# fp32 token rows transposed tile by tile on TensorE, and the causal mask as a ScalarE copy with a GpSimd selection

**Profiler page.** How to read it: one execution, slowest core, us unless ns; L and a number is a source line. 1 busy time by engine, 2 the same in 40 slices (tenths; PEclk the granted TensorE clock), 3 DMA queues, 4 the chain that set the end, 5 groups by cost and what they waited for, 6 DMA issues and landing times.

```text
span 652.6 us, 14709 instructions
## 1 busy us (share of the span) xinstructions
PE 542.7 (83%) x4299; PEld 443.5 (68%) x4300; DVE 430.1 (66%) x809; ACT 280.9 (43%) x582; POOL 395.8 (61%) x415
## 2 busy tenths in 40 slices
PE   0668889788979898841399999999999999999882
PEld 0246677667767776731288888888888888887661
DVE  3789899999999999457055555555555555555431
ACT  3426556365656473530143333334444433334340
POOL 1322345758576675666218777776777777787542
PEclk9878989879898898775599999999999999999997
DMA  8200614171625152424514544444444444443422
GB/s 241 87 2 0 194 61 159 41 222 60 213 77 188 56 180 74 163 97 138 141 19 65 61 57 64 65 65 63 65 60 64 61 61 64 65 60 47 61 29 23
DMA packets 80653, 57.32 MB, mean 88 GB/s; under 512 B 50914, under 2 KB 75106, under 8 KB 80610
## 3 DMA queue, kind: packets, MB, share of 16 engines
q1 hardware_dynamic: 67316, 38.97, 22.8%
q0 software_dynamic: 13296, 17.83, 16.6%
HBM read 22.79 MB, written 24.68 MB: 73 GB/s over the span
## 4 chain that ended last, share of the span: by engine, by line
PE 55%; DVE 28%; issue 6%; DMA 4%; ACT 3%; SPq 2%; POOL 1%; DVEq 0%; POOLq 0%; ACTq 0%
PE ps L550 29%; PE ps L564 14%; DVE ff L757 6%; PE ps L386 3%; DVE wes L835 3%; DVE st L712 2%; PE ps L560 2%; DVE onehot L808 2%; DVE ff L725 2%; DVE xr L844 2%; DVE qt L752 1%; DMA out<-x2T,xT 1%; DVE qq L746 1%; PE ps L379 1%; DMA qt<-wqkv 1%
## 5 line engine op out<-in xcount | busy, mean ns | idle before, releaser
L550 PE MATMUL ps<-rows,wes 128*128 128x256 f16 (+1 forms) x1872 | 203.3, 266 | 21.0 <-DMA rows<-dispatched_rows 19.7
L550 PEld LDWEIGHTS ps<-rows,wes 128*128 x1872 | 174.3, 98 | 45.6 <-issue 22.8
L1082 POOL DMA_INDIRECT out<-x2T,xT x71 | 114.9, 1618 | 91.5 <-DVE x2T L985 72.3
L1020 POOL DMA_INDIRECT dispatched_rows<-rows,dest x64 | 71.7, 1120 | 26.9 <-issue 24.4
L694 ACT ACTIVATE kk<-ps,b1s 128x256 f32<-128x256 f32 (+1 forms) x80 | 36.2, 453 | 95.5 <-PE ps L550 95.4
L694 ACT ACTIVATE qq<-ps,b1s 128x256 f32<-128x256 f32 (+1 forms) x76 | 34.8, 457 | 92.4 <-PE ps L550 92.3
L972 DVE TENSOR_SCALAR ff<-ff 128x1024 f32<-128x1024 f32 (+1 forms) x20 | 14.2, 710 | 89.1 <-ACT ff L696 89.1
L1071 POOL TENSOR_TENSOR wrow<-xT,pt 128x2 f32<-128x2 f32 (+1 forms) x39 | 56.4, 1447 | 9.7 <-DMA xT<-dispatched_rows 9.7
L972 DVE TENSOR_SCALAR at<-at 128x1024 f32<-128x1024 f32 (+1 forms) x19 | 13.2, 693 | 68.0 <-ACT at L696 68.0
L386 PE MATMUL ps<-xT,wp 128*128 128x512 f16 x192 | 48.2, 405 | 9.5 <-ACT kk L632 5.1
L564 PE MATMUL ps<-wes,ots 128*128 x432 | 53.4, 273 | 0.0
(11 more groups left out here) (146 smaller groups left out, 1013.7 us busy)
## 6 DMA issues: line engine op xcount, KB each, us to landing
wst<-we SPq DMA_DIRECT2D x24, 512.0 KB, 3.8
xs<-x SPq DMA_DIRECT2D x8, 512.0 KB, 4.7
xr<-x SPq DMA_DIRECT2D x8, 512.0 KB, 4.2
out<-xr SPq DMA_DIRECT2D x8, 512.0 KB, 2.9
dispatched_rows<-pads SPq DMA_DIRECT2D x9, 260.0 KB, 3.5
out<-x2T,xT POOLq DMA_INDIRECT x71, 3.9
dispatched_rows<-rows,dest POOLq DMA_INDIRECT x64, 3.5
qt<-wqkv SPq DMA_DIRECT2D x1, 768.0 KB, 7.7
```

The lines of the kernel that those rows point to most:

```text
L550: mm = pe.matmul(bank(j)[:, g * RT:g * RT + i.rows], lhs, xTm(i)[:, 2 * c + k, :], start=n == 0, stop=n == len(terms) - 1)
L1020: pool.indirect_dma_start(rows_dram, bass.IndirectOffsetOnAxis(ap=dest[:, z.par, i, c_:c_ + 1], axis=0), rows_i[:, z.par, c_, :], None).th ...
L1082: pool.indirect_dma_start(out, bass.IndirectOffsetOnAxis(ap=meta(z, I32)[:, s, 0:1], axis=0), y_of(z)[:, s], None, compute_op=ALU.add).the ...
```

**Old kernel.**

| | before |
|---|---|
| median of three executions | 654.1 us |
| the profiled execution | 654.47 us, span 652.6 us |
| PE busy | 542.7 us (83%) |
| DVE busy | 430.1 us (66%) |
| POOL busy | 395.8 us (61%) |
| ACT busy | 280.9 us (43%) |
| 139 to 191 us (sequences): PE, DVE, ACT, POOL busy | 47.24, 49.41, 32.63, 39.99 of 52 us, clock 0.93 |
| 390 to 600 us (experts): PE, DVE, ACT, POOL busy | 209.32, 116.80, 83.06, 158.18 of 210 us, clock 1.00 |

**Reference program.**

```python
def attn(x):                       # x: (8, 512, 256), normalised rows
    q = silu(x @ Wq.T)
    f = sigmoid(x @ Wk.T)
    k, g, v = 1.0 - f, log_sigmoid(f), x @ Wv.T
    # per head of 128: S = exp(g_t)[:, None] * S + k_t[:, None] * v_t[None, :];  o_t = q_t @ S
    return rmsnorm(scan(q, k, v, g), norm_w) @ Wo.T

def ffn(x):                        # x: normalised rows
    gate = x @ gate_w
    weights, sel = top_k(gate, k=2)
    weights = softmax(weights)
    h = swiglu(einsum('ecd,td->tec', dense_1_w, x) + b1)   # clipped
    y = einsum('edf,tef->ted', dense_2_w, h) + b2
    return einsum('tkd,tk->td', take(y, sel), weights)

x = x + attn(layernorm(x))
x = x + ffn(layernorm(x))
```

**Modification.** A row is stored in the table as 256 fp32 words, not as two fp16 halves. The transposing load becomes a plain load of the rows with their token and weight words. TensorE transposes each tile in fp32, ScalarE copies the high half out of PSUM and VectorE subtracts for the low half, one tile ahead of the products. In the sequence loop ScalarE copies the scores out of PSUM, and GpSimd zeroes what lies above the diagonal. One of the three weight chunks of an iteration gets its low half from GpSimd, after a second scaling copy on ScalarE. The high and low copies of the rows go, and three small VectorE steps of the routing words are now on ScalarE and, per tile, on GpSimd (five steps, not four). VectorE's last low half waits for GpSimd's, since one counter counts both.

```diff
@@ -217,11 +213,11 @@
         def xTm(i):
-            return flat(rows)[:, i.slot * 4 * RT:i.slot * 4 * RT + 4 * i.rows].rearrange("p (q t) -> p q t", t=i.rows)
-
-        def meta(i, dt):
-
-            return flat(xT).bitcast(dt)[:, i.slot * SR * 4:i.slot * SR * 4 + i.parts * 4].rearrange("p (s w) -> p s w", w=4)
...
@@ -347,11 +343,10 @@
             def tile_in(j, c):
                 i = Tile(j, c)
-                wait_apart(sp, ("g1_done", i.upto(FJ, -3 * FJ)),
+                wait_apart(sp, ("tx_done", i.upto(1, -3)),
                                ("added", i.upto_parts(16, 4)))
                 row = sp.value_load(roff[0:1, bass.ds(i.n, 1)], min_val=0, max_val=SPARE)
-                sp.dma_start_transpose(xTm(i), rows16_dram[bass.ds(row, i.rows), 0:2 * D]).then_inc(xg_in[i.slot], 16)
-                sp.dma_start(meta(i, I32), rows_dram[bass.ds(row, i.rows), D:D + 4].rearrange("(s p) n -> p s n", p=P)).then_inc(xm_in[i.slot], 16)
+                sp.dma_start(row_buffer(rows_i, i), rows_dram[bass.ds(row, i.rows), :].rearrange("(s p) n -> p s n", p=P)).then_inc(xg_in[i.slot], 16)
             for c in range(7):
...
@@ -426,7 +421,7 @@
                 mm.then_inc(S["kt_done"], 1)
             def states(b):
-                wait(pe, "at_ready", b.upto(2 * NH))
+                wait(pe, "at_ready", b.upto(NH))
                 wait(pe, "kts_ready", b.upto(NH))
...
@@ -538,9 +533,19 @@
             iterations(pe, one, 0)
+            def tile_transposed(i):
+
+                wait(pe, xg_in[i.slot], i.turn * 16 + 16)
+                wait(pe, "xl_ready", i.upto(1, -1))
+                for k in range(KD):
+                    for s in range(i.parts):
+                        mm = pe.transpose(bank(4 + i.par)[:, k * i.rows + s * P:k * i.rows + (s + 1) * P],
+                                          row_buffer(rows, i)[:, s, k * P:(k + 1) * P], ident)
+                mm.then_inc(S["tx_done"], 1)
+
             def up(i, e):
-                pe.wait_ge(xg_in[i.slot], i.turn * 16 + 16)
+                pe.wait_ge(S["xl_ready"], i.upto(1))
                 for j in range(FJ):
                     wait(pe, "sv_ready", i.upto(2 * FJ, 2 * j + 2 - 2 * FJ))
...
@@ -573,13 +580,15 @@
                     down(z, pe.value_load(etab[0:1, bass.ds(z.n, 1)], min_val=0, max_val=E - 1))
             pe.wait_ge(S["plan_done"], PLAN)
+            tile(0, -1, u=False, d=False)
             tile(0, 0, d=False)
             for c in range(1, 5):
...
@@ -593,6 +602,9 @@
                 m = b.n * CPS + q
                 act.wait_ge(st_in[slot], (CPS * b.j + (CPS * b.c + q) // 2) * 16 + 16)
                 act.activation(wes[:, 0, bass.ds(m * WCH, WCH)], wst[:, slot], ACT.Copy, scale=SW).then_inc(S["we_high"], 1)
+                if q == 1:
+                    wait(act, "we_high", m + 1)
+                    act.activation(wst[:, slot], wst[:, slot], ACT.Copy, scale=SW).then_inc(S["we_scaled"], 1)
             def normalise1(a):
...
@@ -602,10 +614,9 @@
             def normalise2(b):
                 act.wait_ge(S["rstd2"], b.upto(2))
-                wait(act, "x2t_done", b.upto(KD, 0))
-                wait(act, "rowlo_ready", b.upto(1, 0))
+                wait(act, disp[b.par], b.half * (2 * C * 16))
                 for c in range(C):
-                    act.activation(xn2[:, c], xr[:, c], ACT.Identity, bias=sh2[:, c:c + 1], scale=rs2[:, c:c + 1])\
+                    act.activation(rows[:, b.par, c, 0:D], xr[:, c], ACT.Identity, bias=sh2[:, c:c + 1], scale=rs2[:, c:c + 1])\
                         .then_inc(S["xn2_ready"], 1)
...
@@ -648,15 +659,14 @@
                         act.activation(sq[:, h * L:(h + 1) * L], bank(6 + h), ACT.Square).then_inc(S["sq_ready"], 1)
                     high_weights(b, 0, slot(0))
                     high_weights(b, 1, slot(1))
-                if r:
-                    wait(act, disp[z.par], z.half * (2 * C * 16))
-                    act.activation(rows[:, z.par, :, 0:D], xn2[:], ACT.Copy).then_inc(S["rowhi_ready"], 1)
                 if n:
                     normalise1(a1)
                 if r:
                     act.wait_ge(S["route_a"], z.upto(ROUTE_A))
-                    for i, sign in enumerate((1, -1)):
-                        act.activation(wsig[:, i], gap[:], ACT.Sigmoid, scale=sign / SX).then_inc(S["wsig_ready"], 1)
+                    words = rows[:, z.par]
+                    for i, sign in enumerate((-1, 1)):
+                        act.activation(words[:, :, D + 1 + i], gap[:], ACT.Sigmoid, scale=sign / SX).then_inc(S["wsig_ready"], 1)
+                    act.activation(words[:, :, D + 3], lidx[:, :, 0], ACT.Copy).then_inc(S["wsig_ready"], 1)
                 if p:
...
@@ -671,6 +681,9 @@
                         wait(act, "kt_done", a.upto(NH, h + 1))
                         act.activation(kTs[:, h], bank(6 + h)[:, 0:(C - 1) * P].rearrange("p (c t) -> p c t", t=P),
                                        ACT.Copy).then_inc(S["kts_ready"], 1)
+                        act.wait_ge(S["a_done"], a.upto(NH, h + 1))
+                        wait(act, "ot_done", a.upto(NH, 0))
+                        act.activation(at[:, h], bank(4 + h).rearrange("p (c t) -> p c t", t=P), ACT.Copy).then_inc(S["sc_ready"], 1)
                 if m:
                     normalise2(b)
...
@@ -685,8 +698,16 @@
             act.wait_ge(S["setup"], SETUP)
-            def tile(j, c):
+            def tile(j, c, t=True, u=True):
                 i = Tile(j, c)
+                if t:
+                    a = Tile(j, c + 1)
+                    act.wait_ge(S["tx_done"], a.upto(1))
+                    wait(act, "g1_done", a.upto(FJ, -FJ))
+                    act.activation(xTm(a)[:, 0:KD, :], bank(4 + a.par)[:, 0:KD * a.rows].rearrange("p (q t) -> p q t", t=a.rows), ACT.Copy)\
+                        .then_inc(S["xh_ready"], 1)
+                if not u:
+                    return
                 e = act.value_load(etab[0:1, bass.ds(i.n, 1)], min_val=0, max_val=E - 1)
...
@@ -755,19 +778,6 @@
                 dve.wait_ge(S["qt_ready"], a.upto(1))
                 f = ff[:, h * L:(h + 1) * L]
                 dve.reciprocal(f, f).then_inc(S["re_done"], 1)
-
-            def masks(b):
-
-
-                wait(dve, "ot_done", b.upto(NH, 0))
-                m = const("mask")
-                for h in range(NH):
-                    dve.wait_ge(S["a_done"], b.upto(NH, h + 1))
-                    sc = bank(4 + h).rearrange("p (c t) -> p c t", t=P)
-                    dve.tensor_tensor(at[0:HALF, h], sc[0:HALF], m[0:HALF].unsqueeze(1).broadcast_to((HALF, C, P)), ALU.mult)\
-                        .then_inc(S["at_ready"], 1)
-                    dve.tensor_tensor(at[HALF:P, h, :, HALF:P], sc[HALF:P, :, HALF:P],
-                                      m[HALF:P, HALF:P].unsqueeze(1).broadcast_to((HALF, C, HALF)), ALU.mult).then_inc(S["at_ready"], 1)
...
@@ -812,7 +822,7 @@
             def route_b(z):
-                dve.wait_ge(S["rowhi_ready"], z.upto(1))
+                wait(dve, disp[z.par], z.half * (2 * C * 16))
                 dve.wait_ge(S["rk_done"], z.upto(1))
                 step, k = chain("route_b", z, ROUTE_B)
                 rank = bank(5)[:, 64:64 + C * E].rearrange("p (c e) -> p c e", e=E)
@@ -821,16 +831,11 @@
                 step(dve.tensor_tensor(picked[:], onehot[:], places[:].unsqueeze(1).broadcast_to((P, 2, C, E)), ALU.mult))
                 step(dve.tensor_reduce(place[:], picked[:], AX, ALU.add))
                 step(dve.tensor_copy(dest[:, z.par], place[:]), hold=False)
-                dve.wait_ge(S["wsig_ready"], z.upto(2))
-                words = rows32[:, z.par]
-                step(dve.tensor_copy(words[:, :, D + 3], lidx[:, :, 0]), hold=False)
-                step(dve.tensor_scalar(words[:, :, D + 1], wsig[:, 1], 1 / (SH * SW), None, ALU.mult))
-                step(dve.scalar_tensor_tensor(out=words[:, :, D + 2], in0=wsig[:, 0], scalar=1 / (SH * SW), in1=words[:, :, D + 1],
-                                              op0=ALU.mult, op1=ALU.subtract), hold=False)
                 assert k[0] == ROUTE_B
             def low_weights(b, q):
                 m, slot = b.n * CPS + q, (CPS * b.c + q) % 2
+                wait(dve, "we_low", m)
                 dve.wait_ge(S["we_high"], m + 1)
...
@@ -871,12 +876,8 @@
                     row_stats(b, xr, st2, mv2, "ln2_stats", "ln2_mv")
                 if r:
                     route_b(z)
-                if m:
-                    low_weights(b, 1)
                 if n:
                     low_half(a1)
-                if p:
-                    masks(a)
                 if m:
                     low_weights(b, 2)
...
@@ -962,8 +962,13 @@
             assert k[0] == PLAN
-            def tile(j, c, u=True, d=True):
+            def tile(j, c, t=True, u=True, d=True):
                 i, z = Tile(j, c), Tile(j, c - 1)
+                if t:
+                    a = Tile(j, c + 1)
```

(83 more changed lines are left out.)

**Outcome.** Change in run time: +17.2%.

The changed kernel takes 766.1 us, the median of four executions (763.85 to 767.64), beside 654.0 us for the kernel before, by now the median of four as well; the ratio is 1.172 (95% interval 1.166 to 1.177). It is 112 us slower. The forecast was 689 us, with a range from 673 to 702: the direction was right, the size was not.

What follows compares the result with a forecast made beforehand. The prediction took TensorE's matmuls to bound the expert stage and VectorE nearly all of the sequence iteration. It summed 654 + 22 (experts) + 13 (sequence loop) = 689 us, 8 times in 10 between 673 and 702.

Steps and rivals of the forecast that it cites:

- the expert stage grows by TensorE's added work and a small allowance for new waits: Expert stage: transposes add 18 to 19 us, with new waits and a longer first tile 22 us; dropping the transposing load saves nothing.
- The price of the transposes: Expert stage, TensorE: four fp32 transposes a tile cost 0.52 us, 18 to 19 us over 32 full and 7 half tiles.
- the sequence loop loses 13 us: Sequence stage: state products begin near 209.1, not 207.04; 2 us worse in each of seven iterations, about 13 us.
- The step it was built on: Sequence stage: VectorE sheds near 3.8 us an iteration, but its last weight subtraction waits for GpSimd's, until about 205.9.
- The selections: Sequence stage, GpSimd: two selections after its normalisation steps, each assumed to cost what a 128x512 product does, 1.25 us.
- The way to the other side: Sequence stage: GpSimd quick enough that VectorE never waits; seven iterations lose 3.8 us each, 654 + 22 - 27 makes 649 us.

**Why the prediction had the direction right and the size wrong.**

**The main cause of the outcome** is a wait that the change didn't edit: a row load waits until the output additions of the tile four before have landed. Because TensorE now transposes a tile's rows one tile ahead, it needs them one tile sooner, and only two tiles, not three, fit into one round trip (up products, gated unit, weighting, addition to HBM, row load). The round takes 24.08 us, so a tile takes 12.04 us in place of 8.49. With eight row buffers and the wait moved back the changed kernel took 664.4 us, not 766.1; with the eight buffers and the wait left at four tiles it took 764.1, at five 663.2. The kernel before, given one tile less of this lead and nothing of the change, took 767.4 us.

- **That the expert stage grows by TensorE's added work and a small allowance for new waits, 22 us in all: this step failed.** The stage grew by 118 us. I had read from the kernel before that the chain held nothing but matmuls and took it that the load was off the path after the change as well. It was off it by a small margin: three tiles of 8.49 us make 25.5 us, and in the kernel before a row load landed some 3.3 us before its tile's products began (issued at 398.42 us, landed by 401.7, products from 405.03). Needing the rows one tile sooner takes at least the 8.49 us of a tile from that margin. I never followed what a row load waits for, nor noticed that its user moved ahead by one tile.
- **The price of the transposes came near.** Four fp32 transposes were put at 0.52 us a tile and took 0.44 where TensorE doesn't wait (8.93 - 8.49 us). Without the wait the expert stage took 346.4 us (315.76 to 662.2), 14.2 us over before; 22 had been forecast, with a margin for new waits that did not come there.
- **That the sequence loop loses 13 us: wrong in sign.** (Seven iterations at the forecast 2 us are 14; and the iteration of 29.7 us that was named is the last one, from scan to scan, where six average 31.2.) Six iterations became 2.8 us shorter. The step it was built on is right: VectorE's saved work does turn into waiting for GpSimd, 37.1 us in eight waits. But from the last residual add to the state products an iteration with row statistics took 12.1 us (192.41 to 204.51), not the 13.1 forecast, beside 11.0 before. The selections had been put at the time of a GpSimd product of their size, 1.25 us, and took 0.64; but GpSimd waited 0.25 and 0.62 us for ScalarE's copies of the scores, and 0.28 us passed before VectorE went on. From the end of GpSimd's normalisation steps to VectorE's weight subtraction it thus took 4.54 us (197.00 to 201.54), where 4.67 had been forecast. The larger part of the difference lies ahead of that: the normalisation steps ended 4.59 us after the residual add, not 5.19. And from the state products to the end of the next residual add VectorE's stretch fell from 20.1 us (207.04 to 227.11) to 18.8 us (204.51 to 223.34). Nearly all of that is one small operation (two comparisons, 1.51 us before and 0.29 after), shown in the last section.
- **The way to the other side,** a GpSimd so quick that VectorE never waits, did not come about; had it, the 118 us of the expert stage would still have outweighed the 27 us that it put on the loop.

The 112 us therefore split into about 102 us of the round trip (766.1 - 664.4), about 14 us of work that TensorE was given, and about 5 us gained ahead of the experts (with the wait moved back, the first expert product starts at 315.76 us, not 320.42).

**What to carry to other kernels.**

When a change makes an engine use a loaded tile earlier in its order, follow the load backwards: what frees its buffer, how many tiles lie on the way round, and whether the round trip divided by that number is still under the time of a tile. Here 24.1 / 3 = 8.0 us is under 8.5 to 8.9 us and 24.1 / 2 is far over, so the time jumps by 100 us on one tile of lead. A chain that shows a busy engine alone says nothing of how near the next loop is; the time from a load's landing to its first use does, and here it was 3.3 us before the change, less than the 8.5 us of one tile.

**What the runs showed of the hardware that was not expected.**

A GpSimd selection over 128x512 fp32, which reads one tile, took 0.64 us, where a GpSimd product of that size, which reads two, took 1.25 us on the mean in the kernel before. From the groups of the changed kernel, 191 to 243 us (busy us, mean ns | idle):

```profile
L1063 POOL TENSOR_SCALAR_AFFINE_SELECT at<-at 128x512 f32<-128x512 f32 x4 | 2.6, 640 | 2.0 <-ACT at L686 2.0
```

After each wait TensorE runs slower for a while: four transposes took 1.11 us and 48 products 6.34 us, against 0.44 and 5.24 us where it never waits. After 4.41 us without work the granted clock was 0.50 from 415.22 to 418.20 us, the lower level of 1.2 GHz; with the products running it was 0.96 in the next 1 us and then 1.00, which is 2.4 GHz. Of the 24.08 us of a round, 17.86 are two tiles at full clock, 4.41 the wait, and nearly all of the other 1.8 us these slower stretches (0.67 + 1.10 us).

A VectorE comparison of 128x32 elements became four times shorter on the mean, though nothing in it changed: 188 to 2786 ns before, 183 to 193 ns after. The groups of VectorE to 320 us, before and after:

```profile
L808 DVE TENSOR_TENSOR onehot<-cfs,lidx 128x32 f32<-128x32 f32 x16 | 12.5, 824 | 0.3
```

```profile
L818 DVE TENSOR_TENSOR onehot<-cfs,lidx 128x32 f32<-128x32 f32 x16 | 2.4, 188 | 0.3
```

In the timeline of the kernel before it runs beside GpSimd's products of the keys and ends when they do (225.25 and 225.19 us):

```profile
222.71 2.48 POOL L1026 TENSOR_TENSOR kk<-kk,ff 128x512 f32<-128x512 f32 x2
...
223.74 1.51 DVE L808 TENSOR_TENSOR onehot<-cfs,lidx 128x32 f32<-128x32 f32 x2
```

In the changed kernel GpSimd no longer makes the low half of the rows ahead of these products, so they are over as the comparison starts (190.21 and 190.23 us). VectorE and GpSimd share a pair of SBUF ports, says the Trainium skill (SBUF — State Buffer, Who interferes with whom), and a VectorE instruction with two SBUF inputs contends with a GpSimd instruction that reads SBUF. The two traces agree with that (824 against 188 ns); no run here took this overlap apart alone, so as a cause it is argued, not shown.
